# A graph layer on one core: edge features of a turn in two transfers of five chunks, and all 128 row transfers on one queue

## The chip, the cores and the metric

One core of one Trainium2 chip runs the kernel. The time is device microseconds of one execution, as a median over runs. The engines are called PE (TensorE), DVE (VectorE), ACT (ScalarE), POOL (GpSimd) and SP (SyncE, which here only issues transfers).

## The reference, cut to what matters

```python
h = jnp.maximum(_layernorm(x, axis=-1), 0.0)              # 12500 nodes x 64
src_feat = h[src]                                          # 400000 edges
msg = jnp.concatenate([src_feat, edge_features], axis=-1)  # 64 + 16 values
msg = jax.nn.gelu(msg @ W1 + b1)
msg = msg @ W2 + b2
agg = jax.ops.segment_sum(msg, dst, num_segments=12500)
upd = jnp.concatenate([h, agg], axis=-1)
u = upd @ W3 + b3
u = (u - mu) * jax.lax.rsqrt(var + LN_EPS) * ln_scale + ln_bias
x = x + jax.nn.gelu(u) + h
```

The edges come sorted by dst. All values are float32.

## The kernel before, in words

First the nodes are normalised and multiplied by the node part of W1. The products, 64 values a node, lie in DRAM as `table`. An edge then needs its source's row of `table` plus 16 edge features times the edge part of W1 (and b1).

The 400000 edges are 625 chunks of five tiles of 128 edges. For each chunk POOL gathers five tiles of table rows with one indirect transfer per tile (`gather`, line 632) into a ring `rows` of five slots; PE multiplies the chunk's edge features (`edge`, 80 rows x 128) by `w_edge` into `ps_edge` (line 920) and counts it in `u_ready`; DVE adds the two (`argument`, line 1199, or `part_argument`, line 1217); ACT takes the gelu into `msg` (line 757, counted in `msg_ready`) and copies the indices of the chunk five further on for POOL (line 760); DVE makes a one-hot of the destinations (line 1221), PE multiplies it with `msg` (`windows`, line 967), and DVE adds the result to `sums_all` (line 1235). Each engine works through its own program in order. The edge features have a ring of five slots too, and SP refills a slot as soon as PE has used it (`refill`: a wait on `u_ready`, then a transfer of 40 KB, line 402).

Ten rounds of six chunks and 14 chunks of preparation come first. The rest is 50 turns (`super_round`) of 11 chunks, p = 0 to 10, and a last chunk. Ten chunks of a turn (d = 0 to 9) take the path above. The chunk at p = 2 (`TURN`) is the dense one: POOL gathers nothing for it, nor for one tile each of the chunks d = 1 and d = 9, so POOL makes 48 gathers a turn. Of the seven tiles saved, five are picked on PE by one-hot products from a copy of the table in on-chip memory (`burst`, line 997, and DVE's `lane_one_hot`, line 1286, and `pick`, lines 1304 and 1309, in ten parts, one behind each ordinary chunk of the turn before); three of these fill tiles of the dense chunk and two go to the spare tiles. The dense chunk's fourth tile comes as columns: ACT copies 128 columns of `table_T`, one per edge (line 721), and PE turns them (line 935). Its fifth tile, `FAR`, comes as 128 single transfers of one table row of 256 bytes, straight into a partition each of `rows[:, SLOTS, FAR]`: 117 (`SP_ROWS`) issued by SP (line 495) and 11 by ACT (line 717).

An address is known only from a list in memory, so both engines work in batches (`fetch_rows`, nine of them): one instruction loads up to 16 (`LINE`) values of `sp_list` or `act_list` into registers (line 372), and then come the transfers (13 on SP, up to 2 on ACT, whose other values are the columns). Batches 0 to 7 for turn s + 1 stand in turn s behind the chunks p = 3 to 10, and batch 8 in turn s + 1 behind p = 0. The first batch waits until ACT has read the old rows (`msg_ready` of the dense chunk). SP issues per turn, in this order: a refill per ordinary chunk, batch 8 and the next list (line 477) at p = 0, the parity rows of the columns (line 483, two transfers) at p = 1, the side edges of the dense chunk (line 405) at p = 2, then a refill and a batch at each p, and the keys of the one-hots (line 464) at p = 8 and p = 10.

DVE's addition for the dense chunk (`dense_argument`, line 1320) waits for all 128 rows. It stands behind p = 1 in DVE's program, ahead of that chunk's window sum and the next one-hot. ACT's gelu of it is line 764.

Of the kernel before, what the change touches and what calls it, by code (L numbers as in the profile page):

```python
# [29 lines left out]
ALU = mybir.AluOpType  # L30
# [3 lines left out]
P = 128  # L34
T = 5
SLOTS = 5
RAW = 10
W = 64
NP = 125
# [9 lines left out]
HALVES = [(0, 7), (7, 14)]  # L49
TURN = 2  # L50
SPARE, SPARE2 = 1, 9
SP_ROWS = 117
ACT_ROWS = P - SP_ROWS
SP_PARTS = 4
BATCHES = 9
# [1 line left out]
LIST = BATCHES * LINE  # L57


def portions(n):  # L60
    ends = [n * i // BATCHES for i in range(BATCHES + 1)]
    return [(ends[i], ends[i + 1]) for i in range(BATCHES)]


SP_AT, COLS_AT = portions(SP_ROWS), portions(P)
ACT_AT = []
for first, end in COLS_AT:
    taken = ACT_AT[-1][1] if ACT_AT else 0
# [6 lines left out]
def gnn_layer(nc, x, src_t, side_t, side_row, far_list, far_cols, dst_t, edge_t, side_edge_t, w1, b1, w2_t, b2, w3, b3, ln_scale, ln_bias, out):  # L75
# [50 lines left out]
    with ExitStack() as ctx:  # L126
# [56 lines left out]
        dst_all = sb("dst_all", [P, NT], I32)  # L183
        rel = dst_all[:].bitcast(F32)
        idx = sb("idx", [P, SLOTS, T], I32)
        edge = sb("edge", [KE + 1, MIX, P])
        rows = sb("rows", [P, MIX, T * H])
        COLS = TURNED * P // 2
        table_T = sb("table_T", [P, COLS])
# [9 lines left out]
        sums = sums_all[0:H + 1, :]  # L199
        t_all = sums_all[0:NP, 0:NJ * H]  # L200

        lo_p = sb("lo_p", [P, NCH])
        hi_p = sb("hi_p", [P, NCH])
        lo_q = sb("lo_q", [Q, QS])
        hi_q = sb("hi_q", [Q, QS])
# [31 lines left out]
        def bank(b, n=1):  # L237
# [30 lines left out]
        lane_hot_ready, burst_done, picked_ready, dense_ready, dense_z_ready = (  # L268
            sem("lane_hot_ready"), sem("burst_done"), sem("picked_ready"), sem("dense_ready"), sem("dense_z_ready"))
        edge_landed = [sem(f"edge_landed{s}") for s in range(MIX)]  # L270
        rows_landed = [sem(f"rows_landed{s}") for s in range(SLOTS)]
        sp_list_landed, act_list_landed = sem("sp_list_landed"), sem("act_list_landed")
        part_landed, part2_landed, parity_landed = sem("part_landed"), sem("part2_landed"), sem("parity_landed")
# [1 line left out]
        slab_landed, slab_turned, slab_copied = sem("slab_landed"), sem("slab_turned"), sem("slab_copied")  # L275
        cols_ready, fold_ready, gap_zero = sem("cols_ready"), sem("fold_ready"), sem("gap_zero")
        sp_far_landed = [sem(f"sp_far_landed{i}") for i in range(SP_PARTS)]
        act_far_landed = sem("act_far_landed")
        ranges_landed, out_stored = sem("ranges_landed"), sem("out_stored")

        filled, consts, w_step, w_scaled = sem("filled"), sem("consts"), sem("w_step"), sem("w_scaled")
# [99 lines left out]
            return rows[e:e + 1, SLOTS, FAR].bitcast(U8)  # L381

        def sp_rows_landed(q):
            return 16 * sum(hi - lo for i, (lo, hi) in enumerate(SP_AT) if i * SP_PARTS // BATCHES == q)

        LAST_ROW = (N - 1) * 4 * H

# [12 lines left out]
        def _(sp):  # L400
# [1 line left out]
                sp.dma_start(edge[0:KE, k, :], edge_t[n]).then_inc(edge_landed[k], 16)  # L402

            def load_side_edges(m):
                sp.dma_start(edge[0:KE, SLOTS, :], side_edge_t[m]).then_inc(edge_landed[SLOTS], 16)  # L405


            sp.dma_start(side_all[:, 0:FIRST_SRC], side_t[:, 0:FIRST_SRC]).then_inc(first_src_landed, 16)
# [38 lines left out]
            def refill(n, k, c):  # L447
                sp.wait_ge(u_ready, c + 1)  # L448
                load_edges(n + SLOTS, k)

            def refill_side(m, c):
                sp.wait_ge(u_ready, c + 1)
                load_side_edges(m + 1)
# [33 lines left out]
            def fetch_rows(b, i, first=False):  # L487
                lo, hi = SP_AT[i]
                if i == 0:
                    sp.wait_ge(sp_list_landed, 16 * b + 16)  # L490
                    if not first:
                        sp.wait_ge(msg_ready, super_chunk(b - 1, TURN) + 1)
                    sp.nop(nofuse=True)
                for j, row in enumerate(registers(mybir.EngineType.SP, sp_list[0:1, i * LINE:i * LINE + hi - lo], LAST_ROW)):
                    sp.dma_start(slot_row(lo + j), row_at(row)).then_inc(sp_far_landed[i * SP_PARTS // BATCHES], 16)  # L495
                if i == BATCHES - 1:
                    load_list(b + 1)

            def load_slab(u):
# [56 lines left out]
            sp.wait_ge(raw_turned, RAW)  # L556
            for j in range(PRE):
                n = SLOTS * RAW + j
                refill(n, ring(n), PRE0 + j)
                if j >= PRE - STEPS:  # L560
                    next_key(0, j - (PRE - STEPS))
                if 2 <= j < 1 + BATCHES:
                    fetch_rows(0, j - 2, first=True)

            def super_round(s, last=False):
                for p in range(SUPER):
                    d = step_at(p)
                    if d is None:
                        refill_side(s + RAW, super_chunk(s, p))
                        continue  # L570
                    if not last or d < SLOTS:
                        refill(super_main(s, d), ring(MAIN0 + d), super_chunk(s, p))
                    if not last:
                        next_key(s + 1, d)
                    if d == 0:
                        fetch_rows(s, BATCHES - 1)
                    if d == 1 and not last:
                        load_parity(s + 1)
                    if not last and p > TURN:
                        fetch_rows(s + 1, p - TURN - 1)  # L580

            with sp.Fori(0, S - 1) as s:
# [83 lines left out]
        def _(act):  # L666
# [39 lines left out]
            def fetch_rows(b, i, first=False):  # L706
                (lo, hi), (col, end) = ACT_AT[i], COLS_AT[i]
                if i == 0:
                    act.wait_ge(act_list_landed, 16 * b + 16)
                    act.wait_ge(parity_landed, 32 * b + 32)  # L710
                    if not first:
                        act.wait_ge(msg_ready, super_chunk(b - 1, TURN) + 1)
                        act.wait_ge(u_ready, super_chunk(b - 1, TURN) + 1)
                    act.nop(nofuse=True)
                found = registers(mybir.EngineType.Activation, act_list[0:1, i * LINE:i * LINE + hi - lo + end - col], LAST_ROW)
                for j, row in enumerate(found[0:hi - lo]):
                    nc.scalar.dma_start(slot_row(SP_ROWS + lo + j), row_at(row)).then_inc(act_far_landed, 16)
                for j, node in enumerate(found[hi - lo:]):
                    e = col + j
                    node = nc.s_assert_within(node, 0, COLS - 1, skip_runtime_bounds_check_because="src names a node")  # L720
                    one = nc.scalar.activation(cols[:, e:e + 1], table_T[:, bass.ds(node, 1)], ACT.Copy,  # L721
                                               scale=parity[:, e:e + 1])
                one.then_inc(cols_ready, 1)
                if i == BATCHES - 1:
                    load_list(b + 1)
# [136 lines left out]
        def _(pe):  # L862
# [58 lines left out]
                                 stop=True).then_inc(u_ready, 1)  # L921

            def super_edge_part(s, d, at):
                edge_part(2 * s + (MAIN0 + d) // SLOTS, ring(MAIN0 + d), at)

            def dense_edge_part(b, at, far=True):
                pe.wait_ge(edge_landed[SLOTS], 16 * b + (16 * RAW + 16))
                if not far:
                    nc.tensor.matmul(ps_edge[at][:, 0:T * H], edge[:, SLOTS, :], w_edge[:], start=True,
                                     stop=True).then_inc(u_ready, 1)  # L930
                    return
                nc.tensor.matmul(ps_edge[at][:, 0:T * H], edge[:, SLOTS, :], w_edge[:], start=True, stop=False,
                                 skip_group_check=True)
                pe.wait_ge(cols_ready, BATCHES * b + BATCHES)
                nc.tensor.matmul(ps_edge[at][:, GAP], cols[:], fold[:], start=False, stop=True,
                                 skip_group_check=True).then_inc(u_ready, 1)

            def raw_part(i):
                pe.wait_ge(raw_h_ready, i + 1)
                for q, cols in RAW_PAIRS:  # L940
                    last = nc.tensor.transpose(ps_rawT[0:cols, q * P:(q + 1) * P], raw_h[:, q * 2 * H:q * 2 * H + cols],
                                               ident[:])
                last.then_inc(raw_turned, 1)
                z = ps_edge[place(SLOTS)]
                pe.wait_ge(edge_landed[SLOTS], 16 * i + 16)
                nc.tensor.matmul(z[:, 0:T * H], edge[:, SLOTS, :], w_edge[:], start=True, stop=False,
                                 skip_group_check=True).then_inc(u_ready, 1)
                pe.wait_ge(raw_copied, (i + 1) * (1 + T % 2))
                for q, cols in RAW_PAIRS:
                    last = nc.tensor.matmul(z[:, q * 2 * H:q * 2 * H + cols], raw_hT[0:cols, q, :],  # L950
                                            w1_pair[0:cols, 0:cols], start=False, stop=(q == len(RAW_PAIRS) - 1),
                                            skip_group_check=True)
                last.then_inc(raw_z_ready, 1)
# [79 lines left out]
            end = load_first(PRE0)  # L1033
            for j in range(PRE):
                n = SLOTS * RAW + j + 1
                edge_part(n // SLOTS, ring(n), (j + 1) % 2)
                first, end = end, load_end(PRE0 + j)
                if j >= PRE - STEPS:
                    burst(0, j - (PRE - STEPS))
# [38 lines left out]
        def _(dve):  # L1078
# [44 lines left out]

            dve.wait_ge(dst_landed, 16)
            by_chunk = dst_all[:].rearrange("p (c t) -> p c t", t=T)
            nc.vector.tensor_reduce(lo_p[:], by_chunk, AX.X, ALU.min).then_inc(ends_ready, 1)
            nc.vector.tensor_reduce(hi_p[:], by_chunk, AX.X, ALU.max).then_inc(ends_ready, 1)

            dve.wait_ge(w_landed, W_LANDED)
# [182 lines left out]
            def dense_argument(b, c, at, far=True):  # L1312
                dve.wait_ge(dense_ready, b * T + T)
                if far:
                    for q, landed in enumerate(sp_far_landed):
                        dve.wait_ge(landed, b * sp_rows_landed(q) + sp_rows_landed(q))
                    dve.wait_ge(act_far_landed, b * (16 * ACT_ROWS) + 16 * ACT_ROWS)
                    dve.wait_ge(gap_zero, b + 1)
                dve.wait_ge(u_ready, c + 1)
                nc.vector.tensor_tensor(rows[:, SLOTS, :], rows[:, SLOTS, :], ps_edge[at][:, 0:T * H],  # L1320
# [240 lines left out]
```

## Time and profile before

| | |
|---|---|
| median of 3 runs | 3689.67 us (3689.01 to 3694.21) |
| the profiled execution | 3690.53 us |
| its span, first to last instruction | 3688.8 us |
| mean granted clock of PE | 0.893 of full speed |
| turns (50) | from about 490 us to 3611 us of the span |

Read first which engine is busy, then the chain that ended last: from the last instruction back, at each step to what released it. "SPq" in it is SP's time in issuing and in its registers. "issue" is time in which an engine waited for nothing that the profile shows. An engine's wait is put down to what came last.

### The profile page before, as it was taken

How to read it: one execution, taken by the hardware profiler on the slowest of the kernel's cores; microseconds unless marked ns; L12 is line 12 of the kernel's file. 1: busy time of each engine (PE TensorE's matmuls, PEld its weight loads, DVE VectorE, ACT ScalarE, POOL GpSimd, SP SyncE). 2: the span in 40 equal slices, each digit the busy share in tenths (PEclk: the TensorE clock that was granted, in tenths of full speed). 3: DMA queues.
4: the chain of work that ended last, by engine and by line, in shares of the span. 5: the costliest groups of instructions: out<-in, count | busy, mean ns of one | idle time of the engine just before them, and what ended most of it. 6: DMA issues, size and time to landing. Idle time of an engine off the chain costs nothing.

```text
span 3688.8 us, 97025 instructions
## 1 busy us (share of the span) xinstructions
PE 3110.9 (84%) x18915; PEld 1871.2 (51%) x18916; DVE 1725.3 (47%) x3773; ACT 1713.3 (46%) x7701; POOL 2638.6 (72%) x2795
## 2 busy tenths in 40 slices
PE   2556798989898989899898989898989898989896
PEld 2444454545555555555554545454545455555556
DVE  5533344444444444444444444454444444444445
ACT  3322344545454545454454545454545454545432
POOL 7777777777777777777777777777777777777760
PEclk8555799999999999999999999999999999999995
DMA  7223211111111111111111111111111111111113
GB/s 211 62 66 91 56 43 40 42 40 41 40 41 39 41 40 38 41 38 41 38 42 39 41 39 41 39 41 39 41 39 41 39 41 40 38 41 38 41 37 70
DMA packets 214114, 176.72 MB, mean 48 GB/s; under 512 B 85927, under 2 KB 155561, under 8 KB 213446
## 3 DMA queue, kind: packets, MB, share of 16 engines
q0 software_dynamic: 89360, 94.15, 11.9%
q1 hardware_dynamic: 123265, 79.91, 8.0%
q14 instruction: 270, 2.21, 0.2%
q8 instruction: 17, 0.28, 0.0%
q10 hardware_dynamic: 1202, 0.17, 0.0%
HBM read 157.71 MB, written 16.25 MB: 47 GB/s over the span
## 4 chain that ended last, share of the span: by engine, by line
SPq 59%; issue 21%; PE 9%; POOL 8%; DVE 1%; DMA 1%; DVEq 1%; POOLq 0%; ACT 0%; ACTq 0%
SPq L495 37%; SPq L372 13%; POOL rows L632 7%; PE psum L997 5%; SPq L402 5%; PE psum L967 1%; POOL table_T L621 1%; SPq L483 1%; PE psum L1069 1%; SPq L464 1%; PE psum L920 1%; DMA table_T<-in_x,side_all 0%; SPq L405 0%; SPq L448 0%; SPq L477 0%
## 5 line engine op out<-in xcount | busy, mean ns | idle before, releaser
L632 POOL DMA_INDIRECT rows<-table,idx x2720 | 2578.4, 948 | 939.3 <-issue 770.1
L997 PE MATMUL psum<-region 128*128 128x448 bf16 x10710 | 2178.7, 360 | 1.2 <-issue 1.2
L997 PEld LDWEIGHTS psum<-region 128*128 128x128 bf16 x10710 | 1069.8, 100 | 1068.7 <-issue 178.2
L721 ACT ACTIVATE cols<-table_T,parity 128x1 f32 x6400 | 1235.3, 280 | 789.0 <-issue 786.6
L967 PE MATMUL psum<-hot,msg 128*65 128x64 f32 x6250 | 534.0, 239 | 437.6 <-DVE hot L1221 435.6
L967 PEld LDWEIGHTS psum<-hot,msg 128*65 128x65 f32 x6250 | 510.8, 153 | 585.6 <-DVE hot L1221 509.5
L1221 DVE TENSOR_TENSOR hot<-dst_all,psum 128x320 f32<-128x320 f32 x625 | 304.8, 488 | 599.6 <-issue 599.5
L1286 DVE TENSOR_TENSOR region<-region,psum 128x896 bf16<-128x896 int32 x510 | 551.0, 1080 | 0.0
L920 PE MATMUL psum<-w_edge,edge 81*128 81x320 f32 x1128 | 485.8, 516 | 14.6 <-issue 14.4
L757 ACT ACTIVATE msg<-rows 128x320 f32<-128x320 f32 x564 | 261.1, 463 | 484.8 <-DVE rows L1199 353.3
L1235 DVE TENSOR_TENSOR sums_all<-sums_all,psum 65x64 f32 x625 | 136.2, 218 | 747.9 <-PE psum L967 737.0
L1199 DVE TENSOR_TENSOR rows<-rows,psum 128x320 f32<-128x320 f32 x464 | 220.5, 475 | 128.4 <-DMA rows<-table,idx 113.4
L764 ACT ACTIVATE msg<-rows 128x320 f32<-128x320 f32 x51 | 23.9, 469 | 441.6 <-DVE rows L1320 441.6
L920 PEld LDWEIGHTS psum<-w_edge,edge 81*128 81x128 f32 x1128 | 194.2, 215 | 17.0 <-issue 17.0
L1320 DVE TENSOR_TENSOR rows<-rows,psum 128x320 f32<-128x320 f32 x51 | 24.9, 488 | 301.6 <-DMA rows<-table 301.6
L1309 DVE TENSOR_REDUCE rows<-region 128x64 f32<-128x448 f32 x255 | 158.1, 620 | 8.7
L1304 DVE TENSOR_TENSOR region<-psum,mask 128x448 f32<-128x448 f32 x255 | 157.6, 618 | 2.9 <-PE psum L997 2.9
L760 ACT COPY idx<-src_all 128x5 int32 (+1 forms) x564 | 110.5, 196 | 69.5
L1227 DVE TENSOR_TENSOR dst_all<-dst_all,psum 128x5 f32 (+1 forms) x625 | 97.7, 156 | 79.7 <-issue 71.9
L662 POOL DMA_DIRECT2D out<-region x5 | 4.3, 860 | 84.7 <-ACT region L846 84.7
L621 POOL DMA_INDIRECT table_T<-in_x,side_all x50 | 52.7, 1054 | 15.1 <-issue 15.1
L1217 DVE TENSOR_TENSOR rows<-rows,psum 128x320 f32<-128x320 f32 x100 | 48.8, 488 | 17.0 <-DVE rows L1309 9.4
(140 smaller groups left out, 637.2 us busy)
## 6 DMA issues: line engine op xcount, KB each, us to landing
rows<-table SPq DMA_DIRECT2D x5850, 0.2 KB
rows<-table,idx POOLq DMA_INDIRECT x2720, 2.4
edge<-in_edge_t SPq DMA_DIRECT2D x564, 40.0 KB
region<-key_dram SPq DMA_DIRECT2D x51, 256.0 KB
rows<-table ACTq DMA_DIRECT2D x550, 0.2 KB
region<-key_dram SPq DMA_DIRECT2D x51, 64.0 KB
parity<-parity_dram SPq DMA_DIRECT2D x100, 32.0 KB, 2.5
region<-table SPq DMA_DIRECT2D x7, 448.0 KB, 4.3
```

Source lines behind the costliest of these rows:

```text
L372: _, found = nc.values_load_multi_w_load_instructions(values, engines=bass.OrderedEngineSet([engine]), min_val=0, max_val=top, skip_runtim ...
L402: sp.dma_start(edge[0:KE, k, :], edge_t[n]).then_inc(edge_landed[k], 16)
L495: sp.dma_start(slot_row(lo + j), row_at(row)).then_inc(sp_far_landed[i * SP_PARTS // BATCHES], 16)
L632: nc.gpsimd.indirect_dma_start(out=rows[:, k, t * H:(t + 1) * H], out_offset=None, in_=table[0:N, :], in_offset=bass.IndirectOffsetOnAxis( ...
L721: one = nc.scalar.activation(cols[:, e:e + 1], table_T[:, bass.ds(node, 1)], ACT.Copy, scale=parity[:, e:e + 1])
L757: nc.scalar.activation(msg[:, at, :, 0:H], rows[:, k, :].rearrange("p (t h) -> p t h", h=H), ACT.Gelu_apprx_tanh).then_inc(msg_ready, 1)
L920: nc.tensor.matmul(ps_edge[at][:, 0:T * H], edge[:, k, :], w_edge[:], start=True, stop=True).then_inc(u_ready, 1)
L967: last = nc.tensor.matmul(ps_seg[0:H + 1, 0:W], msg[:, at, t, :], hot[:, t, :], start=(t == 0), stop=(t == T - 1))
L997: last = nc.tensor.matmul(ps_dense[t][:, 0:G * H], lane_hot[half][:, a - lo, :], lanes[:, a, piece, :], start=(a == 0 and piece == 0), sto ...
L1199: nc.vector.tensor_tensor(rows[:, k, :], rows[:, k, :], ps_edge[at][:, 0:T * H], ALU.add).then_inc(z_ready, 1)
L1221: nc.vector.tensor_tensor(hot[:], rel_c.rearrange("p (t a) -> p t a", a=1).broadcast_to([P, T, W]), iota_t, ALU.is_equal).then_inc(hot_rea ...
L1286: nc.vector.tensor_tensor(lane_hot[half], key[:, t * P:(t + 1) * P].rearrange("p (a e) -> p a e", a=1).broadcast_to([P, hi - lo, P]), ps_l ...
```

## The change

The edge features of the turns lie in ten slots of `edge` with an eleventh for the side edges (`SIDE_EDGE`), and come in two transfers of five chunks, 200 KB each (`load_half`): chunks d = 5 to 9 are fetched at p = 0 of their own turn, chunks 0 to 4 of the next turn at p = 6. Each has a semaphore (`half_landed`) in place of the ring's five. SP issues all 128 rows, in eight batches of 16, all of them behind p = 3 to 10 of the turn before; the ninth batch at p = 0 is gone on SP, and the next list is loaded behind the eighth. ACT keeps its nine batches of columns and issues no rows. The table `lo_p` of the start moves into a part of `table_T` to make room.

```diff
-SP_ROWS = 117
+SP_ROWS = 128
...
-def portions(n):
-    ends = [n * i // BATCHES for i in range(BATCHES + 1)]
-    return [(ends[i], ends[i + 1]) for i in range(BATCHES)]
-SP_AT, COLS_AT = portions(SP_ROWS), portions(P)
+def portions(n, batches):
+    ends = [n * i // batches for i in range(batches + 1)]
+    return [(ends[i], ends[i + 1]) for i in range(batches)]
+SP_BATCHES = SP_ROWS // LINE
+SP_AT, COLS_AT = portions(SP_ROWS, SP_BATCHES), portions(P, BATCHES)
...
-        edge = sb("edge", [KE + 1, MIX, P])
+        edge = sb("edge", [KE + 1, 2 * SLOTS + 1, P])
...
-        lo_p = sb("lo_p", [P, NCH])
+        lo_p = table_T[:, RAW * T * H // 2 + NCH:RAW * T * H // 2 + 2 * NCH]
...
+            def load_half(s, half):
+                n = super_main(s, half * SLOTS)
+                lo = SLOTS - half * SLOTS
+                sp.dma_start(edge[0:KE, lo:lo + SLOTS, :],
+                             edge_t[bass.ds(n, SLOTS)].rearrange("n k p -> k n p")).then_inc(half_landed[half], 16)
...
             for j in range(PRE):
                 n = SLOTS * RAW + j
-                refill(n, ring(n), PRE0 + j)
+                if n + SLOTS < MAIN0:
+                    refill(n, ring(n), PRE0 + j)
+                if j == 1:
+                    load_half(0, 0)
...
-                if 2 <= j < 1 + BATCHES:
+                if 2 <= j < 2 + SP_BATCHES:
                     fetch_rows(0, j - 2, first=True)
...
             def super_round(s, last=False):
...
-                    if not last or d < SLOTS:
-                        refill(super_main(s, d), ring(MAIN0 + d), super_chunk(s, p))
+                    if d == 0:
+                        sp.wait_ge(u_ready, super_chunk(s, 0))
+                        load_half(s, 1)
+                    if d == SLOTS and not last:
+                        sp.wait_ge(u_ready, super_chunk(s, p))
+                        load_half(s + 1, 0)
                     if not last:
                         next_key(s + 1, d)
-                    if d == 0:
-                        fetch_rows(s, BATCHES - 1)
                     if d == 1 and not last:
                         load_parity(s + 1)
-                    if not last and p > TURN:
+                    if not last and TURN < p <= TURN + SP_BATCHES:
                         fetch_rows(s + 1, p - TURN - 1)
...
-                for j, row in enumerate(found[0:hi - lo]):
-                    nc.scalar.dma_start(slot_row(SP_ROWS + lo + j), row_at(row)).then_inc(act_far_landed, 16)
...
             def super_edge_part(s, d, at):
-                edge_part(2 * s + (MAIN0 + d) // SLOTS, ring(MAIN0 + d), at)
+                pe.wait_ge(half_landed[d // SLOTS], 16 * s + 16)
+                nc.tensor.matmul(ps_edge[at][:, 0:T * H], edge[:, (d + SLOTS) % STEPS, :], w_edge[:], start=True,
+                                 stop=True).then_inc(u_ready, 1)
...
-                    dve.wait_ge(act_far_landed, b * (16 * ACT_ROWS) + 16 * ACT_ROWS)
```

On SP, the head of the loop over the turns, before: a refill (line 402), the ninth batch, the next list (477) and the next refill. `ISA` is a wait.

```order
L402 ISA
L402 DMA edge<-in_edge_t 80x128
L372 TENSOR_LOAD sp_list
L495 DMA rows<-table 1x256 x13
L477 ISA
L477 DMA sp_list<-lists_dram 1x144
L448 REGISTER_ALU
L402 ISA
L402 DMA edge<-in_edge_t 80x128
L481 REGISTER_ALU
```

The same place in the changed kernel, whose lines 457, 490 and 492 are the half transfer and the parity transfers.

```order
L457 ISA
L457 DMA edge<-in_edge_t 80x5x128
L490 ISA
L492 ISA
L492 DMA parity<-parity_dram 64x128
```

The batch and both refills are gone from there, and one larger transfer stands in their place.

Still on SP, the middle of the turn before, the pattern of the chunks p = 4 to 7.

```order
L448 REGISTER_ALU
L402 ISA
L402 DMA edge<-in_edge_t 80x128
L372 TENSOR_LOAD sp_list
L495 DMA rows<-table 1x256 x13
```

In the changed kernel, the same stretch around p = 6, with the load now on line 375 and the rows on line 504.

```order
L504 DMA rows<-table 1x256 x16
L587 REGISTER_ALU
L457 ISA
L457 DMA edge<-in_edge_t 80x5x128
L375 TENSOR_LOAD sp_list
```

Only here does an edge transfer stand between two batches; between the others there is nothing, or a key transfer.

And the end of the loop's body in the changed kernel.

```order
L375 TENSOR_LOAD sp_list
L504 DMA rows<-table 1x256 x16
L486 ISA
L486 DMA sp_list<-lists_dram 1x144
L596 REGISTER_ALU
L596 COMPARE_AND_BRANCH
```

The last rows of the next turn's dense chunk now come before the jump back; they stood behind it, in the first block above.

## Rows read from the trace of the kernel before

**Rows 1.** The page's first part: busy time and share of the span.
```profile
PE 3110.9 (84%) x18915; PEld 1871.2 (51%) x18916; DVE 1725.3 (47%) x3773; ACT 1713.3 (46%) x7701; POOL 2638.6 (72%) x2795
```
**Rows 2.** The page's chain that ended last, by line.
```profile
SPq L495 37%; SPq L372 13%; POOL rows L632 7%; PE psum L997 5%; SPq L402 5%; PE psum L967 1%; POOL table_T L621 1%; SPq L483 1%; PE psum L1069 1%; SPq L464 1%; PE psum L920 1%; DMA table_T<-in_x,side_all 0%; SPq L405 0%; SPq L448 0%; SPq L477 0%
```
**Rows 3.** The waits, 1000 to 3500 us: us in total, times, longest.
```profile
PE psum L967 <- DVE hot L1221: 281.3, 40, 7.7
DVE rows L1320 <- DMA rows<-table: 251.1, 40, 6.9
POOL rows L632 <- ACT idx L760: 157.6, 176, 3.1
```
**Rows 4.** SP's timeline, parity transfers of three turns: start us, us.
```profile
564.58 1.25 SPq L483 DMA_DIRECT2D parity<-parity_dram  x2
...
2066.79 1.24 SPq L483 DMA_DIRECT2D parity<-parity_dram  x2
...
3505.87 1.25 SPq L483 DMA_DIRECT2D parity<-parity_dram  x2
```
**Rows 5.** The chain, pieces of one turn in order of time: start us, us.
```profile
2065.30 0.23 SPq L495
...
2069.82 1.13 SPq L372
...
2074.94 0.23 SPq L495
...
2075.79 1.17 SPq L372
...
2077.05 0.26 SPq L495
...
2077.41 0.23 SPq L495
...
2080.95 0.23 SPq L495
...
2119.50 2.41 issue
```
**Rows 6.** Groups of instructions, 1000 to 3500 us: busy, mean ns, idle before.
```profile
L632 POOL DMA_INDIRECT rows<-table,idx x1919 | 1810.6, 943 | 690.8 <-issue 533.2 <-ACT idx L760 157.6
```
**Rows 7.** Single lines (ns min/median/max) and a transfer's landing (us).
```profile
L402 SPq DMA_DIRECT2D edge<-in_edge_t x564: 312/322/3803, 20.0 to 3576.3; - x188
L502 SPq DMA_DIRECT2D sq<-table x7: 407/429/588, 280.5 to 387.0; - x7
region<-table SPq DMA_DIRECT2D x7, 448.0 KB, 4.3
L456 SPq DMA_DIRECT2D hT<-hT_dram x10: 363/382/1967, 73.0 to 372.5; - x10
L372 SPq TENSOR_LOAD <-sp_list x450: 1134/1163/1210, 414.9 to 3559.0; - x150
L372 ACTq TENSOR_LOAD <-act_list x450: 1186/1201/1467, 418.3 to 3553.0; - x150
```
**Rows 8.** The timeline, the dense chunk's addition and gelu in one turn.
```profile
2067.05 0.49 DVE L1320 TENSOR_TENSOR rows<-rows,psum 128x320 f32<-128x320 f32 x1 [5.77 <-DMA rows<-table]
2067.57 0.47 ACT L764 ACTIVATE msg<-rows 128x320 f32<-128x320 f32 x1 [8.43 <-DVE rows L1320]
```
**Rows 9.** The timeline, PE's edge products for d = 5 and for the next turn's d = 0.
```profile
2082.88 0.76 PE L920 MATMUL psum<-w_edge,edge 81*128 81x320 f32 x2
...
2108.66 0.76 PE L920 MATMUL psum<-w_edge,edge 81*128 81x320 f32 x2
```
**Rows 10.** The timeline, the first turn, and SP's last batch of all.
```profile
501.36 0.47 ACT L764 ACTIVATE msg<-rows 128x320 f32<-128x320 f32 x1 [2.57 <-DVE rows L1320]
...
504.61 0.32 SPq L402 DMA_DIRECT2D edge<-in_edge_t  x1
...
3560.27 4.15 SPq L495 DMA_DIRECT2D rows<-table  x13
```

More of the change, by code:

```diff
@@ L36 @@
 SLOTS = 5
+SIDE_EDGE = 2 * SLOTS
 RAW = 10
@@ L200, in gnn_layer @@
         t_all = sums_all[0:NP, 0:NJ * H]
-        lo_p = sb("lo_p", [P, NCH])
+        lo_p = table_T[:, RAW * T * H // 2 + NCH:RAW * T * H // 2 + 2 * NCH]
+        assert RAW * T * H // 2 + 2 * NCH <= COLS - RAW * T * H
         hi_p = sb("hi_p", [P, NCH])
@@ L270, in gnn_layer @@
         edge_landed = [sem(f"edge_landed{s}") for s in range(MIX)]
+        half_landed = [sem(f"half_landed{s}") for s in range(2)]
         rows_landed = [sem(f"rows_landed{s}") for s in range(SLOTS)]
@@ L277, in gnn_layer @@
         sp_far_landed = [sem(f"sp_far_landed{i}") for i in range(SP_PARTS)]
-        act_far_landed = sem("act_far_landed")
         ranges_landed, out_stored = sem("ranges_landed"), sem("out_stored")
@@ L383, in sp_rows_landed @@
         def sp_rows_landed(q):
-            return 16 * sum(hi - lo for i, (lo, hi) in enumerate(SP_AT) if i * SP_PARTS // BATCHES == q)
+            return 16 * sum(hi - lo for i, (lo, hi) in enumerate(SP_AT) if i * SP_PARTS // SP_BATCHES == q)
         LAST_ROW = (N - 1) * 4 * H
@@ L404, in load_side_edges @@
             def load_side_edges(m):
-                sp.dma_start(edge[0:KE, SLOTS, :], side_edge_t[m]).then_inc(edge_landed[SLOTS], 16)
+                sp.dma_start(edge[0:KE, SIDE_EDGE, :], side_edge_t[m]).then_inc(edge_landed[SLOTS], 16)
             sp.dma_start(side_all[:, 0:FIRST_SRC], side_t[:, 0:FIRST_SRC]).then_inc(first_src_landed, 16)
@@ L494, in fetch_rows @@
                 for j, row in enumerate(registers(mybir.EngineType.SP, sp_list[0:1, i * LINE:i * LINE + hi - lo], LAST_ROW)):
-                    sp.dma_start(slot_row(lo + j), row_at(row)).then_inc(sp_far_landed[i * SP_PARTS // BATCHES], 16)
-                if i == BATCHES - 1:
+                    sp.dma_start(slot_row(lo + j), row_at(row)).then_inc(sp_far_landed[i * SP_PARTS // SP_BATCHES], 16)
+                if i == SP_BATCHES - 1:
                     load_list(b + 1)
@@ L928, in dense_edge_part @@
                 if not far:
-                    nc.tensor.matmul(ps_edge[at][:, 0:T * H], edge[:, SLOTS, :], w_edge[:], start=True,
+                    nc.tensor.matmul(ps_edge[at][:, 0:T * H], edge[:, SIDE_EDGE, :], w_edge[:], start=True,
                                      stop=True).then_inc(u_ready, 1)
                     return
-                nc.tensor.matmul(ps_edge[at][:, 0:T * H], edge[:, SLOTS, :], w_edge[:], start=True, stop=False,
+                nc.tensor.matmul(ps_edge[at][:, 0:T * H], edge[:, SIDE_EDGE, :], w_edge[:], start=True, stop=False,
                                  skip_group_check=True)
@@ L945, in raw_part @@
                 pe.wait_ge(edge_landed[SLOTS], 16 * i + 16)
-                nc.tensor.matmul(z[:, 0:T * H], edge[:, SLOTS, :], w_edge[:], start=True, stop=False,
+                nc.tensor.matmul(z[:, 0:T * H], edge[:, SIDE_EDGE, :], w_edge[:], start=True, stop=False,
                                  skip_group_check=True).then_inc(u_ready, 1)
@@ L1035, in _ @@
                 n = SLOTS * RAW + j + 1
-                edge_part(n // SLOTS, ring(n), (j + 1) % 2)
+                if n < MAIN0:
+                    edge_part(n // SLOTS, ring(n), (j + 1) % 2)
+                else:
+                    super_edge_part(0, 0, (j + 1) % 2)
                 first, end = end, load_end(PRE0 + j)
@@ L1125, in _ @@
             by_chunk = dst_all[:].rearrange("p (c t) -> p c t", t=T)
-            nc.vector.tensor_reduce(lo_p[:], by_chunk, AX.X, ALU.min).then_inc(ends_ready, 1)
+            nc.vector.tensor_reduce(lo_p, by_chunk, AX.X, ALU.min).then_inc(ends_ready, 1)
             nc.vector.tensor_reduce(hi_p[:], by_chunk, AX.X, ALU.max).then_inc(ends_ready, 1)
@@ L1536 @@
     for lo, hi in SP_AT:
-        far += [rows_of[:, lo:hi]] + [pad] * (LINE - (hi - lo))
+        far += [rows_of[:, lo:hi]]
+    far += [pad] * (LIST - SP_ROWS)
     for (lo, hi), (col, end) in zip(ACT_AT, COLS_AT):
```

## The prediction

> **What bounds the kernel now.** The busy shares come first [rows 1]: PE is busy 84% of the span of 3688.8 us, POOL 72%, DVE and ACT under half. No compute engine is full, so something makes them wait. The chain that ended last says what [rows 2]: 37% of it is SP's own issuing on line 495 alone, one table row per transfer, and 13% line 372, the load of row addresses into registers. SP is not among the busy engines at all; its cost shows only in this view and in its timeline.
>
> The wait list of the steady stretch from 1000 to 3500 us, 40 turns, shows who pays [rows 3]. DVE waits 251.1 us in 40 waits, 6.3 us a turn, in front of line 1320, the addition that needs the 128 fetched rows. PE waits 281.3 us in 40 waits, 7.0 each, for the one-hot that DVE makes behind that addition. POOL waits 157.6 us for ACT's index copies.
>
> The pace: the first parity transfer of a turn is issued at 564.58 and, 47 turns on, at 3505.87 [rows 4], so a turn takes 2941.29 / 47 = **62.58 us**. Between the pieces of SP's chain lie hundredths of a microsecond, apart from a few stops of about 0.35 us and one of 2.41 us a turn, at the jump back to the loop's head [rows 5]; SP waits for no semaphore. Its serial issuing is the turn. The others have room: DVE stands 6.3 us a turn, and POOL, with 1919 gathers in 40 turns, 48 each, spends (1810.6 + 533.2) / 40 = 58.6 us on them and the gaps between them [rows 6]. Each of its 176 waits for ACT also holds the gap of 0.30 us that stands between any two gathers (533.2 us in some 1740 gaps), 176 x 0.30 / 40 = 1.3 a turn; so POOL needs **59.9 us**. That is the next floor.
>
> **The change on SP, step by step.** Durations are pieces of one turn of that chain [rows 5].
>
> 1. *Eight refills go.* Ten chunk transfers a turn become two of five chunks. From the end of a row transfer (2074.94 + 0.23) to the start of the register load at 2075.79 lie 0.62 us; without a refill about 0.05 stays. So a refill costs 0.57 with its wait and address arithmetic, and eight give back **-4.56**.
> 2. *Two refills become 200 KB transfers.* An issue of 40 KB takes 0.322 us (median of 564); the nearest form of three dimensions, 128x14x64 with 448 KB, takes 0.429 [rows 7]. I take 0.43: 2 x 0.11 = **+0.22**. Bounds: 0.32 as now, and 3.80, the longest edge issue; that one stands early, among large transfers, while in a turn the rows around it move 0.2 KB each, so I stay at the form that is nearest.
> 3. *Eleven more rows*, 117 to 128. Row transfers from 2077.41 to 2080.95 are 11 steps in 3.54 us, 0.322 each: **+3.54**.
> 4. *One batch less*, 9 to 8. From the start of a load to the first row is 1.26 us (2075.79 to 2077.05), and the first row's step is 0.04 longer than the rest: **-1.30**.
> 5. *Loads of 16 values.* SP loads 13 values in 1.163 us; ACT, whose lines hold 14 or 15 columns and up to two rows, nearly always 16, loads in 1.201 [rows 7]. 8 x 0.038 = **+0.30**. Bounds: nothing, and growth in proportion to the values, 1.163 x 16 / 13 = 1.431, which makes 8 x 0.27 = 2.15.
>
> Sum: -4.56 + 0.22 + 3.54 - 1.30 + 0.30 = **-1.80 us**, a turn of 60.78. On term 5 a rule speaks: the Trainium skill, Runtime: NRT & Kernel Launch, section Instruction fetch mechanics, has a register load cost about 200 ns per register even in bulk. By it three more values would add 4.8 us a turn in place of 0.30, and the sum would be +2.7; but then 13 values would take 2.6 us, where this trace has 1.163, so page and row disagree and the row decides.
>
> **What could fill the place.** The fetch for the next turn is now issued wholly before the turn ends. Between the last row and the next load lay 4.3 us (2065.53 to 2069.82) [rows 5]; two refills leave it (-1.14), the jump back (2.7 with its branch) and a half transfer (0.68 with its wait) enter it: 6.5 us. The last row had been issued at 2065.53 and the addition began at 2067.05, 1.5 us later; ACT had read the tile at 2068.04 [rows 8]. So SP comes to its wait for msg_ready 5.0 us after the addition's start and finds it open for 4.0. The second half goes out about 2 us after the addition's start, and the first edge product that reads it is the one at 2082.88, 15.8 us after it; the next turn's first half goes out three batches of 6.5 behind the fetch's start, at 24.5, and is read at 41.6 (2108.66) [rows 9]. The 448 KB stage loads take 4.3 us to land [rows 7], so some 9 and 12 us are left. The waits of both halves are for products that PE made a chunk or more before. ACT loses 11 issues a turn; its work is behind line 1320 at the stall, not ahead of it, so I count zero, and if POOL becomes the limit an earlier index copy is worth nothing either, since POOL is then behind ACT. The edge memset at the start grows by under 1 us beside the first loads, and lo_p in table_T costs no instruction: zero.
>
> **From turn to kernel.** Up to 500 us gathers set the pace, so the preparatory chunks give nothing. In the first turn SP's refill behind the dense chunk waited for PE until 504.61, while ACT had released the tile at 501.83 [rows 10]; the fetch then begins 3.2 us earlier (its load began 0.5 behind that refill). Then come 48 periods, 48 x 1.80 = 86.4. In the last fetch a little less: it had no jump back, from the parity issue at 3505.87 to its end at 3564.42 it took 58.55, less 3.03 for parity to load (2066.79 to 2069.82), 55.5; now 60.78 - 6.5 = 54.3, which is 1.2. Sum 90.8 us, off the profiled execution's 3690.5 us (1.7 us of it lies outside the span); that execution is 0.8 above the median of 3689.7. **Forecast: 3599 us.** 49 stalls of DVE should remain, at about 4.5 us a turn.
>
> **Rivals.**
> *A, POOL becomes the bound.* If SP gains more than the 2.7 us between 62.58 and 59.9, the gathers hold the turn there. It needs both prices of terms 2 and 5 at their low ends (a gain of 2.32) and more, such as fewer stops in issuing. Time: 48 x 2.7 + 4 = 134 off, 3556: a floor under everything. Chance 0.08.
> *B, no change.* The register load grows in proportion to the values: 1.85 us a turn more, a turn of 62.6, and only the first turn's 3 us and the last's are left, about 3685. The skill's runtime page gives a mechanism of this kind. By its figure the time would be some 3820. Against it: ACT's 1.201. Chance 0.05, a fifth of it for a growth beyond proportion, which is slower.
> *C, slower: the large transfer holds SP's issuing.* Its 400 pieces of 512 bytes have to be handed on before the rows behind it can be. The place is the issue on the new line 457, twice a turn; it decides from 0.43 + 1.80 / 2 = 1.33 us each. An hT load once took 1.967 [rows 7]; at that price a turn is 1.27 us longer than now, +58, about 3748; at 3.80 it is 4.94 longer, some 3925. Against it: the seven issues of 448 KB at 0.407 to 0.588. Chance 0.06.
> *D, a half arrives late and PE waits for it.* The 9 and 12 us speak against it, and a wait of PE under 4 us would vanish in the stall. Chance 0.02, anywhere between forecast and no change.
>
> **How the numbers follow.** Forecast 0.79; its own range is 3574 (both prices low) to 3638 (half transfers at 0.6 us, loads at 1.25, which makes the turn 0.8 us dearer). A measurement of this kernel tells about 0.2%, 7 us, from no change. Range 3556 to 3638: it takes in A and leaves out B, C and part of D. Faster: forecast, A and half of D, 0.88; within 0.2%: 0.05; slower: C and the last fifth of B, 0.07.
>
> **What would show it.** Parity issues 60.8 us apart; blocks of 16 rows, 5.1 us long, with 1.2 us of load between them; line 457 at 0.43; the wait before the row addition near 4.5 us a turn; POOL's wait for ACT once a turn at about 1 us in place of 2.6 and more. The forecast is wrong if SP shows waits on u_ready or msg_ready in the loop, if the load of 16 takes over 1.3 us, if line 457 takes over 1 us, or if DVE waits for gathered rows in every turn.

## The result, and the profile after

| | before | after |
|---|---|---|
| median | 3689.34 us (3688.74 to 3694.21, 4 runs) | 3668.65 us (3666.58 to 3672.89, 4 runs) |
| profiled execution: span | 3688.8 us | 3665.9 us |
| a turn (47 of them, between parity issues) | 62.58 us | 62.18 us |

The ratio is 0.9943 (95% interval 0.9925 to 0.996): 21 us faster, where 90 were forecast, and outside the range. The page of the changed kernel, its busy times and its chain by line, which answer to [rows 1, 2]:

```profile
PE 3121.0 (85%) x18915; PEld 1868.3 (51%) x18916; DVE 1734.4 (47%) x3773; ACT 1715.3 (47%) x7701; POOL 2646.4 (72%) x2795
...
SPq L504 42%; SPq L375 12%; POOL rows L646 6%; PE psum L1011 4%; POOL table_T L635 1%; SPq L492 1%; PE psum L1086 1%; SPq L473 1%; SPq L457 1%; PE psum L981 1%; PE psum L937 1%; SPq L408 1%; SPq L486 0%; DMA table_T<-in_x,side_all 0%; DMA rows<-table,idx 0%
```

SP is still the bound, and in the loop it still waits on no semaphore. The waits of the others from 1000 to 3500 us, against [rows 3]:

```profile
PE psum L981 <- DVE hot L1238: 247.3, 40, 7.3
DVE rows L1336 <- DMA rows<-table: 231.4, 40, 6.8
POOL rows L646 <- ACT idx L772: 112.1, 121, 3.1
```

DVE waits 5.8 us a turn before the row addition, not 4.5. SP's timeline gives the turn as in [rows 4], (3485.09 - 562.78) / 47 = 62.18:

```profile
562.78 1.21 SPq L492 DMA_DIRECT2D parity<-parity_dram  x2
...
3485.09 1.22 SPq L492 DMA_DIRECT2D parity<-parity_dram  x2
```

So the turn became 0.40 us shorter in place of 1.80. The single lines of the change (ns min/median/max) are as cheap as forecast or cheaper, as against [rows 7]:

```profile
L457 SPq DMA_DIRECT2D edge<-in_edge_t x100: 322/335/421, 411.3 to 3541.9; - x100
...
L375 SPq TENSOR_LOAD <-sp_list x400: 1143/1184/1290, 415.8 to 3534.9; - x134
```

What is new stands in the chain at the head of SP's loop. The changed kernel's pieces there, start us and us:

```profile
2050.35 0.05 SPq L596
2050.40 2.46 issue
2052.87 0.05 SPq L596
2052.97 0.07 SPq L457
2053.09 0.03 SPq L457
2053.12 2.09 issue
2055.20 0.33 SPq L457
...
2080.68 0.39 issue
...
2104.92 0.36 issue
```

and the stops of the kernel before within a turn, beside the 2.41 us of [rows 5]:

```profile
2068.28 0.39 issue
...
2093.32 0.35 issue
...
2118.39 0.35 issue
```

Behind the jump back (2.46 us) SP now stops a second time, 2.09 us, in front of the half transfer. This is one turn; over 41 turns the second stop lies between 1.79 and 2.21 us, 1.96 as a mean. Counting the pieces of the chain that are not "issue" gives the pattern: in both kernels the stops outside the jump stand exactly 128 instructions apart. Before, the first comes 48 instructions behind the loop's head and the loop has 309; after, it comes three behind the head and the loop has 298. The pages have a queue named instruction, one line each, before and after:

```profile
q14 instruction: 270, 2.21, 0.2%
```

```profile
q14 instruction: 510, 4.18, 0.4%
```

A transfer on it moves 8.2 KB (2.21 MB / 270), and a turn has five before and ten after. (Only five of the ten are SP's, as a run below shows.) The theory that follows: SP's code comes in pieces of 128 instructions, a loop over too many pieces has them loaded again each turn, and a border close behind the jump is the worst place, since there was no time to load ahead. The starts of the 8.2 KB transfers in the trace bear this out. Behind the jump of the changed kernel, which ends at 2050.40, one starts at 2051.30, and the loop's first instruction runs at 2052.87. The next starts only then, at 2053.74, and the instruction behind the border runs at 2055.20.

The change moved the head of the loop by 45 instructions (24 more rows ahead of it, two instructions each, less the few that the missing refills saved) and so moved the border to it. The rivals: the 200 KB transfer has to wait behind the row transfers, or its wait on `u_ready` is slow.

### The profile page after: what moved, and what is told of

Its sections match the earlier page's. It is cut to its first block, busy times and chain, and to the rows that moved or that the text cites. A ratio compares the mean times of both kernels' runs of the same rounds, so it can differ in the third digit from the quotient of the medians.

```text
span 3665.9 us, 95251 instructions
## 1 busy us (share of the span) xinstructions
PE 3121.0 (85%) x18915; PEld 1868.3 (51%) x18916; DVE 1734.4 (47%) x3773; ACT 1715.3 (47%) x7701; POOL 2646.4 (72%) x2795
## 4 chain that ended last, share of the span: by engine, by line
SPq 59%; issue 22%; POOL 8%; PE 7%; DVE 1%; DMA 1%; DVEq 1%; ACT 0%; POOLq 0%; ACTq 0%
SPq L504 42%; SPq L375 12%; POOL rows L646 6%; PE psum L1011 4%; POOL table_T L635 1%; SPq L492 1%; PE psum L1086 1%; SPq L473 1%; SPq L457 1%; PE psum L981 1%; PE psum L937 1%; SPq L408 1%; SPq L486 0%; DMA table_T<-in_x,side_all 0%; DMA rows<-table,idx 0%
## 5 line engine op out<-in xcount | busy, mean ns | idle before, releaser
L1216 DVE TENSOR_TENSOR rows<-rows,psum 128x320 f32<-128x320 f32 x464 | 220.7, 476 | 175.8 <-DMA rows<-table,idx 165.8
L937 PEld LDWEIGHTS psum<-w_edge,edge 81*128 81x128 f32 x1000 | 163.0, 204 | 3.6 <-issue 3.6
L1336 DVE TENSOR_TENSOR rows<-rows,psum 128x320 f32<-128x320 f32 x51 | 24.9, 487 | 262.9 <-DMA rows<-table 260.4
```

Of the source, the lines that this page charges most:

```text
L937: nc.tensor.matmul(ps_edge[at][:, 0:T * H], edge[:, (d + SLOTS) % STEPS, :], w_edge[:], start=True, stop=True).then_inc(u_ready, 1)
L1216: nc.vector.tensor_tensor(rows[:, k, :], rows[:, k, :], ps_edge[at][:, 0:T * H], ALU.add).then_inc(z_ready, 1)
```

## The experiments

The tool of most runs is a shift: instructions that wait for what is long there, put ahead of SP's loop, so that nothing changes in a turn but the place of its code. A wait and the `nop` behind it make one instruction: the shift by 45 below raises the page's count from 97025 to 97070. The kernel before was measured again beside each group of runs, at 3694.36 us beside the first three below, 3694.60 beside the next four and 3688.80 beside the last three, and the ratios are to that.

```diff
+            for _ in range(8):
+                sp.wait_ge(filled, 3)
+                sp.nop(nofuse=True)
             with sp.Fori(0, S - 1) as s:
                 super_round(s)
```

**The changed kernel shifted by 8.**

> The changed kernel with eight more instructions on SP (waits long satisfied) just ahead of the loop over the turns, nothing else. Theory (code loading): SP's stops in the changed kernel stand 128 instructions apart, and the 2.1 us in front of line 457 is such a stop that falls three instructions behind the loop's head, so soon after the jump back that the next piece of code is not there yet. Eight instructions push the head into that next piece: the stop is gone, a turn falls from 62.2 to about 60.1 us, POOL's 60.1 becomes the bound with it, and the time is 3665 - 98 = about 3570 us. Rival 1 (the queue: the half transfer has to wait for the row and list transfers ahead of it) and rival 2 (the wait on u_ready): eight instructions outside the loop change nothing, 3668 us, and the 2.1 us stay in front of line 457.

Measured: 3566.04 us, ratio to before 0.9651 (0.9635 to 0.9668), a turn of 59.91 us. The 2.1 us are gone, and SP no longer bounds; its own waits from 1000 to 3500 us, none before, and the group of POOL's gathers, which answers to [rows 6]:

```profile
SPq L502 <- ACT msg L779: 96.6, 40, 2.7
...
SPq L492 <- ACT cols L736: 13.3, 23, 0.9
```

```profile
L649 POOL DMA_INDIRECT rows<-table,idx x1989 | 1876.5, 943 | 606.6 <-issue 599.6 <-ACT idx L775 7.0
```

SP is ahead by 2.4 us a turn, and POOL has stopped waiting for ACT (7.0 us in place of 112.1): the gathers are the turn. Eight instructions outside the loop are worth over 100 us, and both rivals fall. That the time also came out as expected is in part luck. I had taken away one stop of 2.1 us, but in this trace the others are gone too: of the 2.46 us at the jump 0.20 is left, and the floor of POOL hides the difference.

**The kernel before shifted by 45**, which puts its border where the change had put it.

> The kernel before with 45 more such instructions on SP ahead of the loop. In its trace the first stop of a turn, 0.39 us, comes 48 instructions behind the loop's head; 45 more ahead put it three behind, where the changed kernel has it. Theory (code loading): a stop of about 2.1 us takes the place of 0.39, a turn goes from 62.58 to 64.3 us and the time to 3689 + 48 x 1.7 = about 3771 us, with the 40 KB transfers and ACT's rows as they were. Rivals 1 and 2 (the 200 KB transfer or its wait make the stop): 3690 us, no stop over 0.5 us but the one at the jump.

Measured: 3774.6 us, ratio 1.0219 (1.0202 to 1.0236), a turn of 64.34 us. Its chain at the loop's head reads like the changed kernel's, with a 40 KB refill (line 402) behind the second stop:

```profile
2099.18 2.58 issue
2101.76 0.05 SPq L585
2101.86 0.07 SPq L402
2101.99 0.03 SPq L402
2102.02 2.23 issue
```

So the stop belongs to the place in the code and not to the large transfer.

**The kernel before shifted by 50.**

> The kernel before with 50 more such instructions: the head lies two into a fresh piece of 128, and the 309 instructions of its loop cross two borders a turn in place of three. Theory (code loading): one stop of 0.39 us less, a turn of 62.2 us, 3689 - 19 = about 3670 us, which is the changed kernel's time without any of its change. If stops are not tied to the place in the code: 3690 us.

Measured: 3564.14 us, ratio 0.9648 (0.9632 to 0.9664), a turn of 59.94 us. My expectation was wrong by 106 us, on the good side. Not one stop went but all of them; at the jump 0.20 us is left. The page's instruction queue, and the chain by engine:

```profile
q14 instruction: 30, 0.25, 0.0%
...
POOL 37%; issue 20%; SPq 16%; PE 10%; ACT 5%; ACTq 3%; DMA 3%; DVE 3%; DVEq 2%; POOLq 0%
```

No code is loaded in the loop at all. At 2 into a piece 309 instructions lie in three pieces; at 80, where the kernel before has its head (48 short of a border), they lie in four. The theory F that three pieces are kept and four are not came from this run. The kernel before reaches the gathers' floor without any of the change.

**The change in two halves**, both at the place of the shifted kernel before, 125 into a piece. The first keeps nine batches and ACT's rows, and changes only the edge features:

```diff
-SP_ROWS = 128
+SP_ROWS = 117
-SP_BATCHES = SP_ROWS // LINE
+SP_BATCHES = BATCHES
...
+                    if d == 0:
+                        fetch_rows(s, SP_BATCHES - 1)
...
+                for j, row in enumerate(found[0:hi - lo]):
+                    nc.scalar.dma_start(slot_row(SP_ROWS + lo + j), row_at(row)).then_inc(act_far_landed, 16)
...
+            for _ in range(49):
+                sp.wait_ge(filled, 3)
+                sp.nop(nofuse=True)
```

> Half of the change: the edge features in two transfers of five chunks a turn, but 117 rows in nine batches on SP and 11 on ACT as before. 49 further instructions ahead of SP's loop put its head where it lies in the changed kernel and in the kernel before shifted by 45 (both stop for 2.1 to 2.2 us three instructions behind the head). Term sum: 64.34 us a turn of the shifted kernel before, less eight refills (8 x 0.57) and with two half transfers that are issued like small ones: 59.8 us, which is the gathers' 59.9, so POOL and SP tie: a turn of 59.9 to 60.3, 3564 to 3585 us. If the refills were not what holds SP, it stays at 3774.

Measured: 3564.51 us, ratio 0.9651 (0.9635 to 0.9667), a turn of 59.93 us. Beside the 64.34 us of the kernel before at that place this is at least 4.41 a turn for the edge transfers; POOL's floor cuts the rest off. From 1000 to 3500 us the wait before the row addition is down to 1.3 us a turn, and SP waits in its loop for almost nothing:

```profile
DVE rows L1345 <- DMA rows<-table: 52.8, 40, 1.7
```

```profile
SPq L474 <- DVE region L1311: 4.1, 16, 0.3
```

So SP's own work here is 59.8 us a turn, as the term sum gave. It still loads code (270 transfers), and its stops are those of the changed kernel, 5.20 us a turn as a mean; the gathers hide them.

The second half has the rows of the changed kernel and the ten refills of before:

```diff
-SP_ROWS = 117
+SP_ROWS = 128
...
-                    if d == 0:
-                        fetch_rows(s, BATCHES - 1)
...
-                    if not last and p > TURN:
+                    if not last and TURN < p <= TURN + SP_BATCHES:
                         fetch_rows(s + 1, p - TURN - 1)
...
+            for _ in range(124):
+                sp.wait_ge(filled, 3)
+                sp.nop(nofuse=True)
```

> The other half: 128 rows in eight batches on SP, none on ACT, with ten refills of one chunk a turn as before, and 124 further instructions ahead of SP's loop for the same place of its head. Term sum: 64.34 + 3.54 (eleven rows) - 1.30 (one batch) + 8 x 0.02 (loads of 16 values, 1.184 in the changed kernel against 1.163) = 66.7 us a turn, 3774 + 48 x 2.4 = about 3890 us. If a batch with its load costs more than eleven rows, the other way: under 3774.

Measured: 3880.95 us, ratio 1.0512 (1.0494 to 1.0529), a turn of 66.50 us: 2.16 more than the same place without it, against 2.40 expected. The move of the rows to SP costs, and the edge transfers pay for it.

**Three pieces or four.** The changed kernel shifted by 83 and by 93: its head lies 80 and 90 into a piece, its end at 378 and 388, and three pieces end at 384.

> The changed kernel with 83 further instructions ahead of SP's loop: its 298 instructions then begin 80 into a piece of 128 and end in the third. Theory F (SP keeps three pieces and not four): no piece is loaded again in a turn, no stops, the gathers' 59.9 us a turn, 3566 us. Rival G (only a border close behind the jump hurts): jump 2.4 and two borders stay, about 60.1 us a turn, 3575, with five code loads a turn for SP.

> The same with 93: the loop begins 90 into a piece and reaches into a fourth. Theory F: the loads are back, 2.4 us at the jump and three borders of 0.35 to 0.4, a turn of 62.18 - 2.09 + 0.37 = 60.5 us, about 3587 us, 20 more than the run with ten instructions fewer. Rival G: no jump in the stops between the two, 3575 to 3587 and five loads of SP in both.

Measured: 3565.46 us (ratio 0.9653, 0.9637 to 0.9669) and 3604.76 us (ratio 0.9757, 0.9741 to 0.9773), turns of 59.92 and 60.83 us. The code loads are 272 and 511, five of them a turn ACT's in both:

```profile
q14 instruction: 272, 2.22, 0.2%
```

```profile
q14 instruction: 511, 4.19, 0.4%
```

With 83 SP's stops are gone, with 93 a turn has 2.5 to 3.0 us at the jump (2.73 as a mean) and three stops of 0.35 to 0.38. Ten instructions make 39 us, where I had expected 20; G falls.

Two more runs fix the limit to one instruction, on the kernel before, whose head a shift of 123 puts at 75, so that 309 instructions end on place 384.

> The kernel before with 123 further instructions ahead of SP's loop: by the count of the traces its 309 instructions then fill the rest of a piece of 128, 53, and the two behind it to the last place. Theory F (three pieces are kept): 30 code loads, no stops, the gathers' turn of 59.9 us, 3564 us. If room is needed behind the last instruction, or the number is less sharp: 3690 us.

> The same with 124, one more, so that the jump back is the first instruction of a fourth piece. Theory F: that piece must be loaded each turn, and with it the others: stops of 2.4 us at the jump and three more, 62 to 62.6 us a turn, 3670 to 3690 us, over 100 us more than with one instruction fewer. If the limit is another: the same time as with 123.

Measured side by side on one chip: 3570.24 us (0.9679, 0.9663 to 0.9695) with 123 and 3716.43 us (1.0075, 1.0058 to 1.0092) with 124. One instruction that runs once costs 146 us. Instruction queue and chain by engine, with 123 and then with 124:

```profile
q14 instruction: 31, 0.25, 0.0%
...
POOL 49%; issue 22%; SPq 7%; PE 6%; ACT 4%; DMA 4%; ACTq 3%; DVE 2%; DVEq 2%; POOLq 1%
```

```profile
q14 instruction: 271, 2.22, 0.2%
...
SPq 58%; issue 21%; PE 9%; POOL 8%; DVE 1%; DMA 1%; DVEq 1%; ACT 0%; POOLq 0%; ACTq 0%
```

The chain of the run with 124 at the end of the loop shows the border just ahead of the jump, the jump, and the next border 52 instructions on:

```profile
2069.48 0.35 issue
2069.88 3.27 issue
...
2082.59 0.38 issue
```

The stop at the jump is 2.97 to 3.28 us over 41 turns, where it was 2.39 to 2.79 before the change, after it and with the shift by 45; this puts the turn at 63.16, above my 62 to 62.6. The traces offer a reason that no run here tests. With the border right ahead of the jump, two code loads follow the jump, one 0.6 to 0.9 us and one 1.1 to 1.2 us after it in three turns, as if the first were for the piece behind the border and the second, for the jump's target, came after it. In the kernel before, with the border five instructions ahead, the first starts within 0.1 us of the jump and the second 0.9 to 1.0 us after it.

**ACT's code.** The changed kernel shifted by 8 on SP still had 270 loads. Here ACT's head is put back too.

```diff
+            for _ in range(22):
+                act.wait_ge(filled, 3)
+                act.nop(nofuse=True)
             with act.Fori(0, S - 1) as s:
                 super_round(s)
```

> The changed kernel shifted by eight on SP, and 22 further instructions ahead of ACT's loop, which put its head back where it lay before the change (ACT issues eleven rows fewer ahead of the loop, two instructions each). Theory (code loading on ACT too): the five code loads a turn that were left with the shift on SP are ACT's; they go, 30 code loads in all in place of 270. ACT is hidden behind the gathers: 3562 to 3566 us. Rival: the five belong to another engine, and the count stays at 270.

Measured: 3572.04 us, ratio 0.9683 (0.9666 to 0.9699), a turn of 60.03 us, and 30 loads:

```profile
q14 instruction: 30, 0.25, 0.0%
```

The five were ACT's, and they cost nothing that can be seen: with them the changed kernel shifted by 8 has 0.9651, without them 0.9683, and the shift by 123, measured beside the latter, 0.9679. The time is 6 us above my upper bound because the floor itself lay higher in this group: turns of 60.03 and 60.04 us, gathers of 946 ns in place of 943 or 944. Why it did is open.

ACT's trace of the changed kernel fits theory F as well. A stop of 1.2 us stands six instructions behind its loop's head, which puts the head at 122 in a piece, and the head of before, 22 instructions on, at 16. From 122 the 319 instructions of its loop reach into a fourth piece; from 16 both they and the 341 of before end in the third. In the changed kernel ACT also stood up to 6.2 us at its first column batch. That was not its code: with SP shifted and ACT not, the longest such wait is 1.7 us.

## Why the prediction was wrong

- **SP bounds by serial issue: right.** Wherever SP's loop lies in four pieces SP is the chain and waits for nothing, except in the half change, where its 59.8 us tie with the gathers.
- **The terms of the sum: right to 0.3 us.** Where before and changed kernel both lie in four pieces with no border behind the jump (the changed one shifted by 93) the turn is 62.58 - 60.83 = 1.75 us shorter, the time 90 us, ratio 0.9757; forecast were 1.80 and 91. That it is so close is luck: the saving was larger than forecast, and the stops at that place are 0.2 longer. With a border close behind the jump in both it is 64.34 - 62.18 = 2.16. Taken alone: the half transfer issues in 0.335 in place of 0.43 (term 2 is 0.03, not 0.22), the load of 16 takes 1.184 in place of 1.201 (term 5 is 0.17, not 0.30), and terms 3 and 4 with it make 2.41 against 2.16 measured in the rows-only run. The remeasured sum is -2.12.
- **The step that failed: the stops were carried over unchanged.** The prediction read "a few stops of about 0.35 us and one of 2.41 us a turn, at the jump back" and gave them no term. In the turns shown they were 2.41 + 0.39 + 0.35 + 0.35 = 3.50 us before, and 2.46 + 2.09 + 0.39 + 0.36 = 5.30 after; as means of 41 turns 3.59 and 5.25, which is 1.66 more. Without its stops SP's turn is 62.58 - 3.59 = 58.99 before and 62.18 - 5.25 = 56.93 after, 2.06 shorter, near the -2.12 of the remeasured sum; less the 1.66 this leaves the 0.40 measured. 47 x 0.40 and 1.8 us in the first turn (3.2 had been put there) make 20.8 at the last parity issue, and the medians differ by 20.7. With the stops unchanged, 48 x 2.06 would have brought about 3590 us, inside the range; that is an estimate.
- **Rival A, POOL becomes the bound: not here, but its time was right.** At 59.9 us a turn the runs end at 3564 to 3566 us, where 3556 was given as the floor. It was said to need "fewer stops in issuing", and that is what the shifts do.
- **Rivals B, C, D: wrong.** Three more values add 0.02 us to a load, line 457 never takes more than 0.42 us in its own issue, and PE has no wait on a half. By the 200 ns for each register that the Trainium skill gives (Runtime: NRT & Kernel Launch, Instruction fetch mechanics) a load of 16 would last 3.2 us. It takes 1.184, so the prediction was right to set that rule aside here. The lists lie in on-chip memory; what a load from elsewhere costs, no run shows.
- **The cover: right.** SP finds `msg_ready` open in the changed kernel. The changed kernel waits for it only in the shifted runs where POOL bounds.

The Trainium skill, Runtime: NRT & Kernel Launch, section Instruction fetch mechanics, the section that the prediction cited for term 5, also says that a taken branch whose target lies outside the two blocks that an engine holds stalls until the block is loaded. By this rule the 2.41 us at the jump are a cost of the loop's size. The traces agree in this (30 code loads and 0.20 us at the jump in three pieces). They do not show the blocks of 256 instructions that the Trainium skill gives, but pieces of 128, and of those three stay.

## What to carry to other kernels

When an engine that issues many small transfers is the bound, its stops belong in the sum: count the instructions between them, and the loop's length and place. Here the loop just failed to fit into three pieces of 128 instructions, and moving its head by 50 instructions gave 130 us, more than the whole change was forecast to give. And when an edit moves the loops of such a program, the kernels should be compared with the loops at the same place, or the place is what is measured. Other kernels were not run; whether the limit is the same there is not shown.

## What the runs showed that I had not expected

- SP's loop of 309 instructions takes 59.9 to 60.0 us a turn or less (the gathers hide it) when it lies in three pieces of 128, and 62.58, 63.16 or 64.34 when it reaches into a fourth, by where the borders fall. The limit is sharp to one instruction: 3570.24 against 3716.43 us. A turn over four pieces has five loads of SP's code, so one more than the loop has pieces. If that one is loaded ahead behind the loop's end, SP would have room for four pieces, three of the loop and the one ahead; this is inferred from the counts and not tested.
- A border three instructions behind the head costs 1.8 to 2.2 us, one 38 or more behind it 0.34 to 0.41.
- Removing instructions can bring the loads in: ACT had none in its loop before, and five a turn once it had 22 instructions fewer ahead of the loop and 22 fewer in it.
- The fastest kernels, 3564 to 3566 us, are the kernel before with 50 idle instructions, the changed one with 8 or 83, and the half change; all stand on POOL's 48 gathers of 1.25 us a turn (with the gap behind each), so the change shows in none of their times. It shows in SP's waits: 0.8 us a turn as a mean in the kernel before shifted by 50, and 2.7 in the changed one shifted by 8, so that SP needs 59.2 and 57.2 us a turn of its own.
